# Graph attention, one graph per step: transposes first, one small-tile stretch, a folded factor

## What was changed

A step of TensorE does all four sets of transposes first, with six of the twelve values-projection matmuls among them, then the values product of all 16 heads and the scores of all 16 heads of the next graph in one piece, then the other six values-projection matmuls, the first query unit, the output projection and the other three units. ScalarE copies the values after three exponentials, and its unit copies stand at other places among the exponentials. VectorE does the row scales of the first heads ahead of the residual sum, and the rest in another order; the cut of x comes behind both copies of transposed probabilities. The factor -2 on adj moves from an operation of its own into the minima, with the query scale changed from -s to s/2.

```diff
--- before.py
+++ after.py
@@ -46,7 +46,7 @@
     C = D // P
     HD = D // HEADS
     HC = P // HD
-    SCALE = float(D) ** -0.5
+    HALF_SCALE = 0.5 * float(D) ** -0.5
     GN = GROUP * P
     UNITS = 2 * C // GROUP
     AHEAD = 12
@@ -64,7 +64,6 @@
         xt_lo = sb("xt_lo", [P, 2, C, GN], F32R)
         x_nat = sb("x_nat", [P, UNROLL, D])
         adj_nat = sb("adj_nat", [P, UNROLL, P])
-        neg_bias = sb("neg_bias", [P, 2, P])
         qk = sb("qk", [P, 2, 2, C, GN])
         v_sb = sb("v_sb", [P, UNROLL, D])
         neg_s = sb("neg_s", [P, HEADS * P])
@@ -96,7 +95,6 @@
         adj_in = [sem(f"adj_in{i}") for i in range(UNROLL)]
         x1_out = [sem(f"x1_out{i}") for i in range(UNROLL)]
         xt_hi_done, xt_lo_done = sem("xt_hi_done"), sem("xt_lo_done")
-        bias_done = sem("bias_done")
         qk_ps = sem("qk_ps")
         qk_done = [sem("qk_even_done"), sem("qk_odd_done")]
         v_ps, v_done = sem("v_ps"), sem("v_done")
@@ -157,7 +155,7 @@
                     sp.wait_ge(xt_lo_done, g + 1)
                     load_xt(g + 2, s // 2)
                 if exists(t, last, UNROLL):
-                    sp.wait_ge(bias_done, t + 1)
+                    sp.wait_ge(min_done, HEADS * (t + 1))
                     sp.dma_start(adj_nat[:, s], io["adj"][t + UNROLL]).then_inc(adj_in[s], 16)
                     sp.wait_ge(res_done, t + 2)
                     sp.dma_start(x_nat[:, s], io["x"][t + UNROLL]).then_inc(x_in[s], 16)
@@ -190,12 +188,10 @@
                         mm.then_inc(v_ps, 1)
                     yield
 
-            def scores(s, halfway=lambda: None):
+            def scores(s):
 
                 par, j = (s // 2) % 2, s % 2
                 for c in range(C):
-                    if c == C // 2:
-                        halfway()
                     for r in range(HC):
                         rows = slice(r * HD, (r + 1) * HD)
                         mm = pe.matmul(bank[r][:, c * P:(c + 1) * P],
@@ -260,30 +256,33 @@
                 else:
                     values = iter(())
                 pe.wait_ge(v_done, t + 1)
-                some_values(2)
                 transposes(0)
                 transposes(1)
+                some_values(2)
+                transposes(2)
+                transposes(3)
                 some_values(4)
-                transposes(2)
-                some_values(1)
-                weighted_values(0)
-                transposes(3)
-                some_values(1)
-                weighted_values(1)
-                some_values(1)
-                weighted_values(2)
-                weighted_values(3)
+                for c in range(C):
+                    weighted_values(c)
                 if exists(t, last, 1):
 
 
                     for done in qk_done:
                         pe.wait_ge(done, 2 * (t + 1 - (s + 1) % 2) + 4)
-                    pe.wait_ge(pt_even, 2 * t + 2)
-                    pe.wait_ge(pt_odd, 2 * t + 2)
-
-
-                    scores((s + 1) % UNROLL, lambda: some_values(3))
-
+                    scores((s + 1) % UNROLL)
+                some_values(6)
+
+                def next_unit(k):
+
+                    ahead = s + 3
+                    if k == 0 and s % 2:
+                        pe.wait_ge(xt_lo_done, i * 2 + ahead // 2 + 1)
+                    pe.wait_ge(qk_done[k % 2], AHEAD // 2 + 2 * t + k // 2)
+                    qk_unit(AHEAD + 4 * t + k, k, ahead % 2, (ahead // 2) % 2, BANK_B - k % 2)
+
+                more_units = exists(t, last, 3)
+                if more_units:
+                    next_unit(0)
                 pe.wait_ge(w_lo_done, 4)
                 pe.wait_ge(o_lo_done, t + 1)
                 if exists(t, last, 2):
@@ -295,15 +294,9 @@
                     mm = pe.matmul(bank[BANK_WO][:, :], a[:, k, :], w[:, O, k, :],
                                    start=m == 0, stop=m == len(todo) - 1)
                 mm.then_inc(wo_ps, 1)
-                if exists(t, last, 3):
-
-                    ahead = s + 3
-                    if s % 2:
-                        pe.wait_ge(xt_lo_done, i * 2 + ahead // 2 + 1)
-                    for k in range(UNITS):
-
-                        pe.wait_ge(qk_done[k % 2], AHEAD // 2 + 2 * t + k // 2)
-                        qk_unit(AHEAD + 4 * t + k, k, ahead % 2, (ahead // 2) % 2, BANK_B - k % 2)
+                if more_units:
+                    for k in range(1, UNITS):
+                        next_unit(k)
 
             for_steps(pe, body)
 
@@ -316,7 +309,7 @@
             def copy_qk(n, c, which, par):
                 act.wait_ge(qk_ps, n + 1)
                 nc.scalar.activation(qk[:, par, which, c, :], bank[BANK_B][:, 0:GN], ACT.Copy,
-                                     scale=-SCALE if which == Q else 1.0).then_inc(qk_done[0], 1)
+                                     scale=HALF_SCALE if which == Q else 1.0).then_inc(qk_done[0], 1)
 
             def exps(t, heads):
                 for h in heads:
@@ -354,14 +347,15 @@
                 act.wait_ge(pv_ps, t + 1)
                 nc.scalar.activation(o_hi[:, :, :], bank[BANK_O][:, :].rearrange("p (c n) -> p c n", c=C),
                                      ACT.Copy).then_inc(o_hi_done, 1)
+                ahead = s + 3
+                if exists(t, last, 1):
+                    exps(t + 1, range(0, 3))
                 if exists(t, last, 2):
                     copy_v(t + 2, (s + 2) % UNROLL, BANK_WO)
-                ahead = s + 3
-
-                for k, heads in ((0, range(0, 8)), (2, range(8, 14)), (None, range(14, HEADS))):
+                for k, heads in ((0, range(3, 9)), (2, range(9, HEADS))):
                     if exists(t, last, 1):
                         exps(t + 1, heads)
-                    if exists(t, last, 3) and k is not None:
+                    if exists(t, last, 3):
                         copy_qk(AHEAD + 4 * t + k, k, ahead % 2, (ahead // 2) % 2)
 
             for_steps(act, body)
@@ -380,20 +374,17 @@
             def copy_qk(n, c, which, par):
                 dve.wait_ge(qk_ps, n + 1)
                 nc.vector.tensor_scalar(qk[:, par, which, c, :], bank[BANK_A][:, 0:GN],
-                                        -SCALE if which == Q else 1.0, None, ALU.mult).then_inc(qk_done[1], 1)
-
-            def bias(t, s):
+                                        HALF_SCALE if which == Q else 1.0, None, ALU.mult).then_inc(qk_done[1], 1)
+
+            def minima(t, s):
 
                 dve.wait_ge(adj_in[s], (t - s) * 4 + 16)
-                nc.vector.tensor_scalar(neg_bias[:, s % 2], adj_nat[:, s], -2.0, None,
-                                        ALU.mult).then_inc(bias_done, 1)
-
-            def minima(t, s):
+                dve.sem_inc(minima_begun, 1)
                 for h in range(HEADS):
                     c, r = h // HC, h % HC
                     nc.vector.tensor_tensor_reduce(neg_s[:, h * P:(h + 1) * P],
-                                                   bank[r][:, c * P:(c + 1) * P], neg_bias[:, s % 2],
-                                                   1.0, BIG, ALU.add, ALU.min,
+                                                   bank[r][:, c * P:(c + 1) * P], adj_nat[:, s],
+                                                   -2.0, BIG, ALU.add, ALU.min,
                                                    neg_max[:, h:h + 1]).then_inc(min_done, 1)
 
             def largest(t, c):
@@ -423,7 +414,6 @@
             cut_xt(0, 0)
             cut_w(Q)
             cut_w(K)
-            bias(0, 0)
             cut_xt(1, 1)
             for n in range(8):
                 if n == C:
@@ -431,7 +421,6 @@
                 if n % 2:
                     copy_qk(n, n % C, n // C, 0)
             dve.wait_ge(s_ps, 1)
-            dve.wait_ge(bias_done, 1)
             minima(0, 0)
             for c in range(C):
                 largest(0, c)
@@ -449,22 +438,22 @@
                     if c == 0 and exists(t, last, 2):
 
                         copy_qk(AHEAD + 4 * t - 1, C - 1, s % 2, ((s + 2) // 2) % 2)
-                    if c == 0 and more:
-                        bias(t + 1, (s + 1) % UNROLL)
-                    if c == 0 and s % 2 and not last:
-
-                        dve.wait_ge(v_ps, t + 1)
-                        dve.wait_ge(xt_in[s // 2], i * 16 + 32)
-                        nc.vector.tensor_copy(xt_hi[:, s // 2], xt_stage[:, s // 2]).then_inc(xt_hi_done, 1)
+                if s % 2 and not last:
+
+                    dve.wait_ge(v_ps, t + 1)
+                    dve.wait_ge(xt_in[s // 2], i * 16 + 32)
+                    nc.vector.tensor_copy(xt_hi[:, s // 2], xt_stage[:, s // 2]).then_inc(xt_hi_done, 1)
                 dve.wait_ge(o_hi_done, t + 1)
                 nc.vector.tensor_tensor(o_lo[:, :, :], bank[BANK_O][:, :].rearrange("p (c n) -> p c n", c=C),
                                         o_hi[:, :, :].bitcast(F32), ALU.subtract).then_inc(o_lo_done, 1)
                 if more:
 
                     dve.wait_ge(s_ps, t + 2)
```

(23 more changed lines are left out.)

## The program it belongs to

```python
# for each graph b: x is 128x512, adj is 128x128
q, k, v = (split_heads(x @ W.T) for W in (Wq, Wk, Wv))
a = einsum('bhnd,bhmd->bhnm', q, k) * 512 ** -0.5 + (adj + adj)[:, None]
p = softmax(a, axis=-1)
o = einsum('bhnm,bhmd->bhnd', p, v)
x = layernorm(x + merge_heads(o) @ Wo.T)
```

## Where the time went without the edit

| what | value |
|---|---|
| median of 3 runs | 3113.16 us (3112.61 to 3113.67) |
| profiled execution, span | 3111.7 us |
| TensorE busy over the span | 2667.0 us (86%) |
| VectorE busy | 2372.4 us (76%) |
| ScalarE busy | 1474.4 us (47%) |
| GpSimd busy | 1363.7 us (44%) |
| TensorE busy between 100 and 2060 us, in the attention phase | 1956.54 of 1960.00 us, granted clock 1.00 |

### Its profile

How to read it: one execution, slowest core, us unless ns; L and a number is a source line. 1 busy time by engine, 2 the same in 40 slices (tenths; PEclk the granted TensorE clock), 3 DMA queues, 4 the chain that set the end, 5 groups by cost and what they waited for, 6 DMA issues and landing times. The chain is left out here.

```text
span 3111.7 us, 78411 instructions
## 1 busy us (share of the span) xinstructions
PE 2667.0 (86%) x22402; PEld 2175.6 (70%) x22403; DVE 2372.4 (76%) x9058; ACT 1474.4 (47%) x5257; POOL 1363.7 (44%) x1168
## 2 busy tenths in 40 slices
PE   8999999999999999999999999996999999910000
PEld 7888888888888888888888888884777777710000
DVE  5777777777777777777777777775777777599998
ACT  4555555555555555555555555553222222212222
POOL 2333333433433333333334333332656665567775
PEclk9999999999999999999999999996999999855555
DMA  4111111111111111111111111112343343458776
GB/s 142 48 48 58 51 47 55 51 47 55 51 53 52 48 58 47 51 55 51 47 55 51 48 57 48 57 38 70 124 131 120 123 131 119 135 172 258 252 247 210
DMA packets 169425, 277.29 MB, mean 89 GB/s; under 512 B 19378, under 2 KB 52146, under 8 KB 168882
## 3 DMA queue, kind: packets, MB, share of 16 engines
q1 hardware_dynamic: 150962, 243.36, 25.0%
q10 hardware_dynamic: 18432, 33.56, 2.8%
HBM read 184.57 MB, written 92.27 MB: 89 GB/s over the span
## 5 line engine op out<-in xcount | busy, mean ns | idle before, releaser
L529 POOL TENSOR_TENSOR probs<-probs,row_scale 128x512 f32<-128x512 f32 x512 | 562.6, 1099 | 1294.2 <-DVE row_scale L418 1281.4
L324 ACT ACTIVATE probs<-neg_s,neg_max 128x128 f32<-128x128 f32 x2048 | 792.8, 390 | 82.0 <-DVE neg_max L394 82.0
L394 DVE CUSTOM_DVE_ANT_0 neg_s<-att_bank,neg_bias 128x128 f32<-128x128 f32 x2048 | 442.6, 286 | 139.1 <-PE att_bank L201 139.0
L324 ACT ACTIVATION_READ_ACCUMULATOR probs<-neg_s,neg_max 128x1 f32 x2048 | 385.2, 188 | 0.0
L352 ACT ACTIVATE probs_t<-att_bank 128x512 f32<-128x512 f32 x256 | 153.0, 598 | 459.8 <-PE att_bank L239 459.8
L403 DVE TENSOR_REDUCE abs_max<-neg_s 128x4 f32<-128x512 f32 x512 | 340.3, 665 | 0.0
L178 PE MATMUL att_bank<-xt_hi,att_w_hi 128*128 128x256 f32 x2048 | 329.5, 284 | 11.2 <-DVE att_w_lo L373 11.2
L460 DVE TENSOR_TENSOR o_lo<-att_bank,o_hi 128x512 fp32r<-128x512 f32 x128 | 88.5, 692 | 318.2 <-ACT o_hi L355 318.2
L178 PE MATMUL att_bank<-xt_lo,att_w_hi 128*128 128x256 f32 x2048 | 330.1, 284 | 0.0
L178 PE MATMUL att_bank<-xt_hi,att_w_lo 128*128 128x256 f32 x2048 | 329.9, 284 | 0.0
L178 PEld LDWEIGHTS att_bank<-xt_hi,att_w_hi 128*128 128x128 f32 x2048 | 291.0, 192 | 20.6 <-issue 10.8
(11 more groups left out here) (116 smaller groups left out, 5355.4 us busy)
## 6 DMA issues: line engine op xcount, KB each, us to landing
xt_stage<-in_x_t SPq DMA_DIRECT2D x64, 512.0 KB, 3.6
x_nat<-in_x SPq DMA_DIRECT2D x128, 256.0 KB, 2.6
x_scratch<-x SPq DMA_DIRECT2D x128, 256.0 KB, 2.0
g_x<-x_scratch SPq DMA_DIRECT2D x128, 256.0 KB, 2.8
n_x<-x_scratch SPq DMA_DIRECT2D x128, 256.0 KB, 3.5
out_x<-n_out ACTq DMA_DIRECT2D x128, 256.0 KB, 4.1
y_scratch<-g_out SPq DMA_DIRECT2D x96, 256.0 KB, 2.0
n_y<-y_scratch SPq DMA_DIRECT2D x96, 256.0 KB, 3.3
```

Source lines behind the costliest of these rows:

```text
L324: nc.scalar.activation(probs[:, h * P:(h + 1) * P], neg_s[:, h * P:(h + 1) * P], ACT.Exp, bias=neg_max[:, h:h + 1], scale=-1.0, accum_out= ...
L394: nc.vector.tensor_tensor_reduce(neg_s[:, h * P:(h + 1) * P], bank[r][:, c * P:(c + 1) * P], neg_bias[:, s % 2], 1.0, BIG, ALU.add, ALU.mi ...
L529: nc.gpsimd.tensor_tensor(part, part, by, ALU.mult).then_inc(probs_done, 1)
```

## Timing with the edit

Run time went down by 3.3%.

The changed kernel takes 3010.1 us, the kernel before 3113.4 us in the same comparison: a ratio of 0.9667 with a 95% interval of 0.9654 to 0.9681, or 103.3 us less, 0.81 us for each of the 128 steps. The forecast was 3010 us.

What follows compares the result with a forecast made beforehand. TensorE was taken to bound the attention phase: 16.48 us a step, less 1.0 to 1.2 for borders, plus a 0.4 wait, likeliest 15.7. Over 128 steps, 100 us off 3113 gives 3010 us, 8 times in 10 between 2950 and 3055.

Steps and rivals of the forecast that it cites:

- TensorE bounds the step: Attention phase: TensorE is busy 16.45 of 16.48 us a step, so only shortening its order or its waits counts.
- six borders go: TensorE's order: small-tile stretches fall from four to one, saving 0.17 to 0.2 us per border, 1.0 to 1.2 a step.
- TensorE alone: One attention step without waits for other engines: estimated at 15.3 to 15.5 us.
- the chain from scores to scaled probabilities: Scores, minima, exponentials, row scales, GpSimd's scaling: last probabilities ready about 12.0 us after the scores, before the change 11.35.
- TensorE waits these 0.4 us at the last transposes: Last transposes: TensorE arrives some 11.6 us after the scores, probabilities come at about 12.0, a wait of 0.4 us.
- The way to a slower kernel: Chain slips 2 us as VectorE's order delays variance and GpSimd's root: step about 16.8 us, 3155 us; chance slower 0.09.

## Looking back

### Why the prediction was right in the time, and where one step missed

The main cause of the gain is that TensorE changes between full and small tiles less often: the four small-tile stretches of a step became one, and six borders between full and small tiles went. With the four values matmuls put back among the groups of the values product, and nothing else changed, the kernel took 3136.1 us in place of 3010.1: 0.98 us a step, 0.164 us a border. The measured gain is 0.81 us a step. In the trace the stretch of transposes, values projection, values product and scores went from 7.88 to 6.88 us, and the output projection, no longer right behind small tiles, from 2.85 to 2.75 us: 1.10 us, of which the units give 0.27 back.

Point by point:

- That TensorE bounds the step and only its own order or its waits count: right. It is busy 15.61 of the 15.65 us of the step after. With the separate product adj x -2 put back into the changed kernel the time was 3010.3 us, so the VectorE work that the change saves is worth nothing that can be seen.
- That six borders go at 0.17 to 0.2 us each, 1.0 to 1.2 us a step: right. The trace shows 1.10 us where they went, and six put back cost 0.98 us. The price was read off single matmuls between small-tile stretches, 0.40 us from start to start next to 0.23 us in a run of full ones. The Trainium skill, in "TensorEngine Tiling (Array Packing)", section Tiling Modes, says that changing the tiling mode drains TensorE. The trace fits that: the weight loads have gaps of 0.20 to 0.24 us at the borders put back in which nothing was awaited, and two values matmuls set between transposes, where all tiles are full, cost only 0.09 us extra. No run shows by itself that the gaps are such a drain.
- That TensorE alone would need 15.3 to 15.5 us: right. With the waits for the other engines taken away (VectorE's copy of the second unit earlier, GpSimd's third scaling ahead of its root) the kernel took 2965.5 us, a step of 15.34 us.
- That part of the gain is given back in the chain from scores to scaled probabilities: right in size. The prediction put the end of the chain at 12.0 us behind the scores, and it is 12.08. What was given back is the 44.6 us between 3010.1 and 2965.5 us, about 0.35 us a step, where 0.4 was forecast. In the trace it lies at the last three units: 4.59 and 4.70 us in two steps, 4.31 us in the kernel of 2965.5 us.
- That TensorE waits these 0.4 us at the last transposes: wrong. This is the step that failed. The last transposes wait in only a few steps, 8.2 us in all. TensorE waits 0.26 us earlier, before the fourth unit, for VectorE to copy the second unit out of the bank, and so comes to the last transposes about 12.1 us behind the scores, when their data are just there. The prediction saw that VectorE's order holds back the variance; that the same order holds back the copy that frees the bank it left out. Both constraints end at the same moment: with the copy moved ahead alone the wait went to the transposes and the kernel took 3032.8 us; with GpSimd's order alone changed it took 3005.2 us; with both 2965.5 us. The size of 0.4 us does fit the chain alone: without the wait for the copy TensorE came to the last transposes 11.7 us behind the scores, 0.35 us ahead of 12.08 (an estimate across two kernels). That the second constraint, which was not foreseen, cost no more than the first is luck.
- The way to a slower kernel, a chain that slips by about 2 us: it did not happen, but it is real. With TensorE's new order and the old order of VectorE and ScalarE the kernel took 3184.6 us, slower than before. There VectorE does all row scales behind the residual sum, the second of them 9.29 us behind the scores in place of 6.79, and the last transposes started 13.51 us behind the scores in place of 12.1. The exponentials began late too, 2.18 us behind the scores in place of 0.73, but VectorE waited for them only once in the whole run. The forecast of 16.8 us a step and 3155 us for this way is too low by its own terms: a chain 2 us longer than the 11.35 us before ends 1.75 us behind TensorE's 11.6, and 15.3 and 1.75 make 17.05 us, about 3186 us in all, next to 3184.6 measured. The reordering on the other engines is what lets the fewer borders show; no run has it with TensorE's old order, so what it brings by itself stays open.

### What to carry to other kernels

Where TensorE is busy throughout, look at the distance from start to start of single matmuls that stand between small-tile ones: each border between tile shapes cost 0.16 to 0.18 us here, so gather small-tile work into one stretch and let full-tile work fill the waits outside it. Then move the work of the other engines that hangs on the new order along with it, or the gain turns into a wait. And where a wait shows in the profile, ask what ends right behind it: here the kernel became 23 us slower when the wait that showed was removed alone, and 44.6 us faster when the chain next to it was shortened too.

### What the runs showed of the hardware

The fourth row scale of a step takes 0.91 us where the other three, of the same shape, take 0.16, as the timeline of VectorE in the changed kernel shows:

```profile
992.08 0.16 DVE L409 SCALAR_TENSOR_TENSOR row_scale<-abs_max,inv_sum 128x4 f32<-128x4 f32 x1
...
995.10 0.91 DVE L409 SCALAR_TENSOR_TENSOR row_scale<-abs_max,inv_sum 128x4 f32<-128x4 f32 x1
```

It runs while GpSimd does its last two scalings (994.95 to 997.37). In the kernel with both moves, the copy and GpSimd's third scaling ahead, it starts 0.09 us before a scaling ends and takes 0.16 us. In the kernel before, the third row scale takes 0.34 us and ends at 1011.19, the scaling beside it (1010.13, 1.04 us) at 1011.17; the fourth takes 0.80 us. So the long ones start while a scaling runs on GpSimd, and the one whose scaling stands alone in the view ends 0.02 us behind it. What makes them long was not tried.
